# Half-tiles as 64-row products in two row tiles, in an adaptive-norm and feed-forward kernel

## The edit

A half-tile is no longer one accumulation in one bank. Each slot has a bank of its own, and its products take the 64 rows of its slot: with z high, the weights are the 64 columns of the mixing matrix's high part followed by its 64 columns of low part; with z low, 64 columns of zeros followed by the high part. Rows 0 to 63 and 64 to 127 of a bank then hold two parts of a sum. ScalarE copies the four parts of a half-tile into two buffers, and VectorE adds both to x; in the first and the last pair (is_direct) VectorE adds one part of each slot from the bank, and ScalarE copies the other two. The product with the adapter and the biases is also made by slot, 36 rows each, and needs two stored groups of adapter rows, not three. The half-tiles of one tile stand together.

```diff
-                for k, (blk, z) in enumerate(((blk_hi, z_hi), (blk_hi, z_lo), (blk_lo, z_hi))):
-                    pe.matmul(result, blk[:, i, :], z[:, i, HALVES[h]], start=k == 0, stop=False)
+                for k in range(2):
+                    z = (z_hi, z_lo)[k]
+                    cols = slice(CHAN, BLK_W) if k == 0 else slice(0, 2 * CHAN)
+                    for n in range(SLOTS):
+                        pe.matmul(banks[n], blk_w[SLOT[n], i, cols], z[SLOT[n], i, HALVES[h]], start=k == 0, stop=False)
...
-                pe.matmul(result, t_parts[0:UP_ROWS, i, :], b_sel[0:UP_ROWS, i, HALVES[h]],
-                          start=False, stop=True).then_inc(half_done, 1)
+                for n in range(SLOTS):
+                    rows = slice(n * CHAN, n * CHAN + UP_ROWS)
+                    mm = pe.matmul(banks[n], t_parts[rows, i, :], b_sel[rows, i, HALVES[h]], start=False, stop=True)
+                mm.then_inc(half_done, 1)
...
+            def copy_parts(q, i, h):
+                banks = banks_of(q, i, h)
+                act.wait_ge(half_done, half_by(q, i, h))
...
+                    act.wait_ge(first_added, first_by(q, i, h) - 1)
+                act.activation(y[SLOT[0], 1, :], banks[0][SLOT[1], :], ACT.Copy).then_inc(half_copied, 1)
+                act.activation(y[SLOT[1], 1, :], banks[1][SLOT[0], :], ACT.Copy).then_inc(half_copied, 1)
+                if is_direct(q):
+                    return
+                act.wait_ge(half_added, half_by(q, i, h) - 1)
+                for n in range(SLOTS):
+                    act.activation(y[SLOT[n], 0, :], banks[n][SLOT[n], :], ACT.Copy).then_inc(half_copied, 1)
...
+            def add_x(q, i, h):
+                if is_direct(q):
...
+                    for n in range(SLOTS):
+                        dve.tensor_tensor(xo[SLOT[n], i, HALVES[h]], banks[n][SLOT[n], :], xo[SLOT[n], i, HALVES[h]],
+                                          ALU.add).then_inc(direct_added, 1)
...
+                    dve.tensor_tensor(xo[:, i, HALVES[h]], y[:, 1, :], xo[:, i, HALVES[h]], ALU.add).then_inc(half_added, 1)
+                    return
                 dve.wait_ge(x_in[i], (q + 1) * 16)
-                dve.wait_ge(half_done, half_by(q, i, h))
-                dve.tensor_tensor(xo[:, i, HALVES[h]], out_ps[h][:] if result is None else result, xo[:, i, HALVES[h]],
-                                  ALU.add).then_inc(half_added, 1)
+                dve.wait_ge(half_copied, copied_by(q, i, h, 2))
+                dve.tensor_tensor(xo[:, i, HALVES[h]], y[:, 1, :], xo[:, i, HALVES[h]], ALU.add).then_inc(first_added, 1)
+                dve.wait_ge(half_copied, copied_by(q, i, h, 4))
+                dve.wait_ge(first_added, first_by(q, i, h))
+                dve.tensor_tensor(xo[:, i, HALVES[h]], y[:, 0, :], xo[:, i, HALVES[h]], ALU.add).then_inc(half_added, 1)
...
-                products(q, "P2")
-                mix_z(q - 1, 0, 0)
-                products(q, "P6")
-                mix_z(q - 1, 0, 1)
-                products(q, "P7")
-                mix_z(q - 1, 1, 0)
+                products(q, "P2", "P6")
+                for h in range(NH):
+                    mix_z(q - 1, 0, h)
+                products(q, "P7", "P5")
+                for h in range(NH):
+                    mix_z(q - 1, 1, h)
                 if not is_pair(q, LAST):
-                    products(q, "P5", "P3", "P4")
-                    mix_z(q - 1, 1, 1)
+                    products(q, "P3", "P4")
                     return
```

More of the change, by code:

```diff
@@ L61 @@
 SR = SLOTS * RANK
-GROUPS = 3
+NCASE = NLORA + 1
+GROUPS = 2
 SLOT_ROWS = GROUPS * RANK
-NCASE = NLORA + 1
[L68 to L74, removed]
+SUM_ROWS = 2
+CASE_ROWS = SLOT_ROWS + SUM_ROWS
+UP_ROWS = CASE_ROWS + 2
+MISC = CHAN + SLOT_ROWS
+UP_FIRST = SLOTS * 3
+UP_DMAS = SLOTS * 2
 UP_W = LR * HID // P
@@ L225, in adaln_ffn @@
         tile_ps = [t_ps, spare_ps]
+        group_banks = [[group[:, n, :] for n in range(SLOTS)] for group in (group_x, group_a)]
+        out_banks = [ps_h[:] for ps_h in out_ps]
+        tile_banks = [ps_i[:] for ps_i in tile_ps]
         mix_out = sem("mix_out")
@@ L375, in half_by, with is_direct, copied_by, first_by @@
             return q * 4 + (2 * i + h + 1)
+        SLOT = [slice(n * CHAN, (n + 1) * CHAN) for n in range(SLOTS)]
+        def is_direct(q):
+            return is_pair(q, 0) or is_pair(q, LAST)
+        def copied_by(q, i, h, n):
+            if is_pair(q, 0):
+                return 2 * (2 * i + h) + n
+            if is_pair(q, LAST):
+                return 8 + (LAST - 1) * 16 + 2 * (2 * i + h) + n
+            return q * 16 + (4 * (2 * i + h) + n - 8)
+        def first_by(q, i, h):
+            return q * 4 + (2 * i + h + 1 - 4)
+        def direct_by(q, i, h):
+            return (0 if is_pair(q, 0) else 8) + 2 * (2 * i + h + 1)
+        def banks_of(q, i, h):
+            if is_pair(q, LAST) and i == 1:
+                return group_banks[h]
+            return (out_banks, tile_banks)[h]
         quad_at = {"11": (0, 0), "12": (0, 1), "21": (1, 0), "22": (1, 1)}
@@ L477, in _ @@
             sp.wait_ge(up_lo_ready, 1)
-            for g, part in enumerate((up_hi, up_hi, up_lo)):
+            for g, part in enumerate((up_hi, up_lo)):
                 ranks = part[:, 0:UP_W].bitcast(F32)
-                sp.dma_start(up_dram[1:NCASE, g, :].rearrange("c (p f) -> p c f", p=P),
+                rows = slice(g * RANK, (g + 1) * RANK)
+                sp.dma_start(up_dram[1:NCASE, rows, :].rearrange("c r o -> c (r o)").rearrange("c (p f) -> p c f", p=P),
                              ranks.rearrange("p (c f) -> p c f", f=CASE_W)).then_inc(up_out, 16)
-                sp.dma_start(up_dram[0, g, :].rearrange("(p f) -> p f", p=P), ranks[:, 0:CASE_W]).then_inc(up_out, 16)
+                sp.dma_start(up_dram[0, rows, :].rearrange("r o -> (r o)").rearrange("(p f) -> p f", p=P),
+                             ranks[:, 0:CASE_W]).then_inc(up_out, 16)
             for n, part in enumerate((up_hi, up_lo)):
@@ L485, in _ @@
             load_wn(3)
[L486 to L492, removed]
+            sp.wait_ge(ones_made, 2)
+            for slot in range(SLOTS):
+                lo = slot * CHAN + CASE_ROWS
+                sp.dma_start(t_parts[lo:lo + 2, :, 0:CHAN].bitcast(F32), ones[:]).then_inc(ones_in, 16)
+            sp.wait_ge(tm_ready, 3)
+            sp.dma_start(tm_dram, tm_sb[:].rearrange("b n s c -> b n (s c)")).then_inc(tm_out, 16)
             sp.wait_ge(mix_ready, OG // 2)
@@ L565, in _ @@
             refill(1, 0)
-            for i in range(2):
-                store(0, i)
+            store(0, 0)
             reload_x(1, 0)
             refill(1, 1)
+            store(0, 1)
             def body(q):
@@ L690, in blk_high @@
                 if is_pair(q, 0):
-                    act.wait_ge(blk_first, 2 * SLOTS)
+                    act.wait_ge(blk_first, 2)
                 else:
                     act.wait_ge(half_done, half_by(q - 1, i, 1))
-                    act.wait_ge(blk_in[i], q * 16 * SLOTS)
-                act.activation(blk_hi[:, i, :], blk_f[:, i, :], ACT.Copy).then_inc(blk_hi_ready, 1)
+                    act.wait_ge(blk_in[i], q * 16)
+                act.activation(blk_w[:, i, CHAN:2 * CHAN], blk_f[:, i, :], ACT.Copy).then_inc(blk_hi_ready, 1)
             def t_high(q, i):
                 act.wait_ge(t_mixed, tile_by(q, i))
-                act.activation(t_parts[0:MISC, i, :], tile_ps[i][0:MISC, 0:P], ACT.Copy).then_inc(t_hi_ready, 1)
+                if is_pair(q, 0):
+                    act.wait_ge(ones_made, 2)
+                for n in range(SLOTS):
+                    rows = slice(n * CHAN, n * CHAN + SLOT_ROWS)
+                    act.activation(t_parts[rows, i, 0:CHAN], tile_ps[i][rows, 0:CHAN], ACT.Copy).then_inc(t_hi_ready, 1)
+            def copy_parts(q, i, h):
+                banks = banks_of(q, i, h)
+                act.wait_ge(half_done, half_by(q, i, h))
+                if is_direct(q):
+                    if not (is_pair(q, 0) and i == 0 and h == 0):
+                        act.wait_ge(half_added, half_by(q, i, h) - 1)
+                    else:
+                        act.wait_ge(b_red_ready, 1)
+                        act.wait_ge(ws_out, 16 * SUM_ROWS)
+                elif is_pair(q, 1) and i == 0 and h == 0:
+                    act.wait_ge(half_added, half_by(q, i, h) - 1)
+                else:
+                    act.wait_ge(first_added, first_by(q, i, h) - 1)
[3 more added lines that the diff above has]
+                    return
+                act.wait_ge(half_added, half_by(q, i, h) - 1)
+                for n in range(SLOTS):
+                    act.activation(y[SLOT[n], 0, :], banks[n][SLOT[n], :], ACT.Copy).then_inc(half_copied, 1)
             def evict_mix(n):
@@ L715, in tm_rows @@
             def tm_rows():
-                act.wait_ge(const_in, 16)
                 act.wait_ge(agg_b_hi_ready, 1)
```

(156 more changed lines are left out.)

145 lines of the change are left out of this document (87 added, 58 removed).

## What the kernel has to compute

```python
h = gelu(cond @ W0 + b0); h = gelu(h @ W1 + b1)
att = softmax(h @ W2 + b2)
agg_w = einsum('bk,koi->boi', att, weight); agg_b = att @ bias_k
z = einsum('boi,bih->boh', agg_w, x) + agg_b[:, :, None]
y = einsum('bsd,od->bso', z, ffn_weight) + ffn_bias
lo = einsum('bsr,bor->bso', einsum('bsd,brd->bsr', z, A[adapter]), B[adapter])
return x + y + where(use_lora, lo, 0)
```

## The kernel as it stood

| | before |
|---|---|
| median of 3 runs (lowest to highest) | 426.22 us (426.03 to 426.25) |
| the profiled execution, its own time | 426.37 us |
| its span in the trace | 424.5 us |
| TensorE busy | 420.1 us, 99% |
| VectorE busy | 318.9 us, 75% |
| ScalarE busy | 159.8 us, 38% |
| granted TensorE clock | 0.999 |

### Its profile

The page is one execution under the profiler, slowest core; times in us unless marked ns, Lnnn a source line. Parts: engine busy times, 40 slices in busy tenths (PEclk is TensorE's granted clock), DMA queues, the critical chain, the costliest instruction groups (busy, mean ns, idle before and its releaser), DMA issues.

```text
span 424.5 us, 9786 instructions
## 1 busy us (share of the span) xinstructions
PE 420.1 (99%) x3176; PEld 406.0 (96%) x3176; DVE 318.9 (75%) x607; ACT 159.8 (38%) x305; POOL 4.0 (1%) x16
## 2 busy tenths in 40 slices
PE   9999999999999999999999999999999999999996
PEld 9999998999999999999999999999999999999995
DVE  3698967987776868767696776869677685967666
ACT  4778883342331414233141422414132241413311
POOL 2001000000000000000000000000000000000000
PEclk9999999999999999999999999999999999999999
DMA  7997846848464363845536374563637546364455
GB/s 259 315 307 170 294 138 220 269 141 240 145 186 147 118 206 108 238 144 173 160 110 196 125 239 143 160 173 109 188 134 221 160 137 187 111 191 138 145 177 203
DMA packets 37504, 76.69 MB, mean 181 GB/s; under 512 B 14808, under 2 KB 17020, under 8 KB 37488
## 3 DMA queue, kind: packets, MB, share of 16 engines
q1 hardware_dynamic: 37200, 75.93, 57.8%
q10 hardware_dynamic: 288, 0.55, 0.4%
HBM read 57.69 MB, written 18.77 MB: 180 GB/s over the span
## 4 chain that ended last, share of the span: by engine, by line
PE 99%; DVE 0%; issue 0%; DVEq 0%
PE group_a L1267 39%; PE group_x L1267 29%; PE out_ps L1306 10%; PE group_x L1240 6%; PE group_a L1240 6%; PE out_ps L1313 3%; PE spare_ps L1211 2%; PE t_ps L1285 1%; PE spare_ps L1285 1%; PE spare_ps L1330 0%; PE out_ps L1330 0%; PE group_x L1306 0%; DVE xo L976 0%; PE group_x L1313 0%; PE t_ps L1319 0%; PE out_ps L1365 0%
## 5 line engine op out<-in xcount | busy, mean ns | idle before, releaser
L1267 PE MATMUL group_a<-wa_hi,xs 128*128 128x268 f32 x896 | 175.7, 287 | 0.0
L1267 PEld LDWEIGHTS group_a<-wa_hi,xs 128*128 128x128 f32 x896 | 143.4, 188 | 1.8
L1267 PE MATMUL group_x<-wa_hi,xs 128*128 128x268 f32 x672 | 132.4, 287 | 0.0
L1267 PE MATMUL group_a<-wa_lo,xs 128*128 128x268 f32 x448 | 128.2, 286 | 0.0
L1267 PEld LDWEIGHTS group_x<-wa_hi,xs 128*128 128x128 f32 x672 | 107.5, 188 | 0.7
L648 ACT ACTIVATE xs<-raw 128x512 fp32r<-128x512 f32 x84 | 52.5, 626 | 121.9 <-PE group_x L1267 80.9
L1267 PE MATMUL group_x<-wa_lo,xs 128*128 128x268 f32 x336 | 96.2, 286 | 0.0
L1267 PEld LDWEIGHTS group_a<-wa_lo,xs 128*128 128x128 f32 x448 | 84.5, 189 | 1.7
L656 ACT ACTIVATE z_hi<-u 128x536 fp32r<-128x536 f32 x44 | 28.6, 653 | 94.7 <-PE out_ps L1313 83.0
L1267 PEld LDWEIGHTS group_x<-wa_lo,xs 128*128 128x128 f32 x336 | 63.3, 188 | 0.7
L901 DVE TENSOR_TENSOR xs<-raw,xs 128x512 fp32r<-128x512 f32 x84 | 57.7, 688 | 2.2 <-ACT xs L648 2.1
(11 more groups left out here) (141 smaller groups left out, 464.8 us busy)
## 6 DMA issues: line engine op xcount, KB each, us to landing
xo<-in_x SPq DMA_DIRECT2D x32, 512.0 KB, 4.1
out<-xo SPq DMA_DIRECT2D x30, 512.0 KB, 2.7
b_sel<-up_scratch SPq DMA_DIRECT2D x64, 192.0 KB
raw<-in_x_t SPq DMA_DIRECT2D x36, 256.0 KB, 4.4
raw<-in_x_t SPq DMA_DIRECT2D x14, 512.0 KB, 5.4
wn_sb<-in_w_rows SPq DMA_DIRECT2D x8, 512.0 KB, 7.5
w_raw<-in_wa SPq DMA_DIRECT2D x6, 536.0 KB, 9.7
mix_scratch<-mix SPq DMA_DIRECT2D x1, 1024.0 KB, 6.4
```

The lines of the kernel that those rows point to most:

```text
L1267: mm = pe.matmul(group[:, part, 0:PART], xs[:, place, x_part, own], w_part[:, c, cols], start=(c == 0 and k == 0), stop=(c == HK - 1 and k ...
```

## Measured

Change in run time: +18.0%.

| | before | after |
|---|---|---|
| median (lowest to highest) | 426.12 us (426.00 to 426.25) | 504.53 us (499.75 to 509.62) |
| after / before | | 1.180, 95% interval 1.170 to 1.191 |
| span of the profiled execution | 424.5 us | 504.9 us |
| granted TensorE clock, mean | 0.999 | 0.924 |

The account below looks back on a forecast made before the run. TensorE was taken to set the time, busy all 25.00 us of a pair. 426.2 - 14.9 + 9 (excursions) + 5 (lost chain) + 2 (pair 0) + 5 (end) gave about 432 us, 8 in 10 between 421 and 444.

Parts of the forecast that it names:

- The row tiles run side by side: TensorE's half-tile products: six products of 64 rows take three steps, 0.70 us instead of 0.93; 64 half-tiles save 14.9 us.
- An excursion to 64 rows: TensorE changing between 128 and 64 rows: put at 0.3 us each, some 31 of them costing 9 us.
- The row that it was put by: Two 48-row products at 53.39 us in the old TensorE timeline, read as taking 0.43 us, far more than their columns ask.
- The chain of copies, adds and splits to c21: Evictions before the next pair's P1: closes in about 25 us, keeps steady pairs near their old length, eats 5 us.
- The pair that also takes pair 0: VectorE gets eight half-tiles in that pair; 2 us of stalls expected.
- The last four half-tiles: End of the kernel: three dependent VectorE adds each, 2.07 us not 0.69, adding about 5 us behind the last product.
- Serial row tiles: TensorE's half-tile products: the case that row tiles run one after the other, 455 us; no separate chance given.

## Afterwards

### Why the prediction was wrong

The forecast was 432 us and slower; the time was 504.5 us, also slower, but far outside the range of 421 to 444.

**The main cause is the new way of emptying the banks: four ScalarE copies and a second VectorE add for each half-tile, in the chain on which the next pair's first product, P1, waits.** With the DMA fills of the adapter rows split so that the stores behind them were quick, the kernel took 503.2 us with the new evictions and 431.4 us with one VectorE add for a half-tile and no copies: 72 of the 78 us.

- *The row tiles run side by side, and 64 half-tiles save 14.9 us.* This held. Two products on different rows start at the same time and the next two 0.23 us later. The Trainium skill, "TensorEngine Tiling (Array Packing)", section "Tiling Modes", says that different tiles can execute in parallel and that a change of tiling mode drains the engine. The trace agrees: pairs of products have one start, and 0.40 us are lost on the way to 64 rows and back, though no run shows how much of this is the drain.
- *An excursion to 64 rows costs 0.3 us, 9 us in all.* The right kind, a little small: 0.40 us, about 12 us in all. The row that it was put by gave 0.43 us for two products whose 96 columns need some 0.04 us, so nearly 0.4 us stood there already. Without the new evictions and with quick stores a steady pair gained some 0.05 us, where 14.9 less 9 us had promised nearly 0.4 us a pair.
- *The chain of copies, adds and splits to c21, the VectorE sum that empties the accumulator for the next P1, closes in about 25 us and so keeps the steady pairs near their old length.* This is the step that failed. A steady pair took 29.8 us, not 25, and the twelve of them lost 57.8 us of the 80.4 us of span. The forecast added up the copies and adds, but it did not follow what else waits behind them. ScalarE makes the high part of the next mixing weights behind the last copies, and VectorE, whose order puts the low part ahead of c12 (the sum that empties the other accumulator) and c21, stood 2.07 us for it. P1 then waited 2.93 us, and that wait had a price of its own: P1 ran at a granted clock down to 0.50 and took 4.9 us in the mean in place of 3.0. With that one VectorE instruction behind c21 and quick stores the kernel took 461.2 us, 42 us less than with quick stores alone, a pair took 26.1 us, and the clock in the steady pairs stayed at 1.00. So 25 us was nearly right as the length of the chain without this wait, and wrong for the order that was in the diff. How the 30 us from 461.2 to 431.4 us divide between the amount of the new evictions and their place in the order stays open.
- *The DMA side was not weighed at all.* The DMA queue reloads the adapter rows of a tile (a fill), stores the tile's output, and then loads the next x into the same place. The fills went from 48 rows to 34, which reads like less work; the store issued behind them went from 2.7 us to 7.3 us. With the slow stores a pair takes about 27 us by this loop, even without the new evictions (27.3 us). In the kernel as changed this cost nothing that stands clear of the spread of the runs (503.2 us without it, 504.5 us with it), since the chain over c21 was longer; with the low part of the weights moved behind c21 it showed: 479.7 us with slow stores, 461.2 us with quick ones. Splitting each fill into 32 and 2 rows brought the store back to 2.7 us. The Trainium skill, "DMA: Bandwidth & Descriptors", section "Why a DMA increments its semaphore by 16 and not by 1", says that a DMA is spread over the largest number of engines up to 16 that divides the slowest dimension of both its sides; an estimate by that rule puts 34 rows on 2 engines, 32 or 48 on 16. The trace agrees: behind the issue of the 34-row fills the DMA share was 0.13, two of 16 engines, and behind that of the 48-row fills before the change 0.70.
- *The pair that also takes pair 0 loses 2 us.* It lost 12.6 us. TensorE waited 4.65 us for the last add of pair 0 ahead of the next adapter product and 2.35 us for ScalarE's copy of P1. The products behind the two waits, P5 and P6, ran wholly or in part at a clock of 0.50 and took 5.6 and 4.6 us in place of 3.0. With one add for a half-tile and quick stores 5.9 us of the 12.6 remained, of which the 2.35 us wait, with P6 at the lower clock behind it, comes from the new order: two half-tiles stand ahead of P6, not four.
- *The last four half-tiles cost 5 us more.* The adds did what was said: twelve in a row, 8.9 us, where four had ended 3.1 us after the first began. The other 4 us of the 10.1 lie ahead of them: 1.8 us in which the adapter product waited for the copies, and 1.4 us in which the first add waited for the load of x, a wait that was gone with the fills split; about 1 us is not accounted for.

Serial row tiles, the reason given for a time above 450 us, played no part; the time came from the chain.

### What to carry to other kernels

A product that is made cheaper by leaving the sum in parts moves the work to the engines that empty the banks; before counting the gain, follow every instruction that stands behind the new evictions in the same engine's order, up to the product that waits for it, and not only the evictions themselves. A bottleneck that is taken away can show the next one at nearly the same length, so two small remedies have to be tried together as well as one by one: here moving one instruction gave 24.8 us alone, splitting the fills nothing clear of the spread of the runs (1.3 us), and both together 43.4 us. When the shape of a DMA changes, look at the landing time of what is issued behind it, even when the bytes have become fewer.

### What the runs showed of the hardware

- Two products of 64 rows on different halves of the array, into different banks, start together and keep the pace of one, 0.23 us for 512 columns. Going from 128 to 64 rows and back costs 0.40 us.
- In the changed kernel a wait of 2.9 us on TensorE was followed in most pairs by products 0.22 us apart at a granted clock of 0.50, and not 0.125 us apart, for up to 5.5 us; behind the first of the twelve waits, of the same length, the clock stayed up. A wait of 2.35 us in the third pair was followed by the lower clock in this kernel, and by a full clock in the kernel with the fills split and the low part of the weights moved. Behind waits of 0.6 to 1.6 us, as in the steady pairs of the latter, the clock stayed at 1.00.
- A store of 512 KB behind two fills of 34 rows landed after 7.3 us, behind fills of 32 and 2 rows, or of 48 and 3, after 2.7 us. Behind the issue of the 34-row fills the DMA share was 0.13, two of the 16 engines.
